# A semaphore of its own for the second message weight, and where the gate weight is waited for

**Trace summary.** The page is one execution under the profiler, slowest core; times in us unless marked ns, Lnnn a source line. Parts: engine busy times, 40 slices in busy tenths (PEclk is TensorE's granted clock), DMA queues, the critical chain, the costliest instruction groups (busy, mean ns, idle before and its releaser), DMA issues.

```text
span 1319.9 us, 25750 instructions
## 1 busy us (share of the span) xinstructions
PE 1165.1 (88%) x8142; PEld 540.8 (41%) x8142; DVE 841.2 (64%) x1562; ACT 488.8 (37%) x1044; POOL 508.2 (39%) x655
## 2 busy tenths in 40 slices
PE   6799999999999949999999999987894088999978
PEld 3333333333333324444444555544341045555544
DVE  4466666666666610263544563599999967888886
ACT  1155545455555511122221334652211044555531
POOL 1277777777777700000000000355001056777720
PEclk9899999999999969999999989989897589999989
DMA  5388788888888750300000133268427343434401
GB/s 193 137 258 259 255 259 265 273 257 257 260 258 274 241 216 9 127 0 1 0 0 0 32 111 95 49 152 195 126 80 183 64 126 69 80 72 82 81 13 70
DMA packets 210898, 180.78 MB, mean 137 GB/s; under 512 B 146079, under 2 KB 171935, under 8 KB 210818
## 3 DMA queue, kind: packets, MB, share of 16 engines
q1 hardware_dynamic: 183650, 92.96, 25.8%
q0 software_dynamic: 25920, 84.96, 20.8%
q10 hardware_dynamic: 1248, 1.91, 0.4%
HBM read 150.50 MB, written 29.27 MB: 136 GB/s over the span
## 4 chain that ended last, share of the span: by engine, by line
PE 63%; DVE 15%; DMA 11%; issue 6%; ACT 2%; POOL 2%; DVEq 0%; SPq 0%; ACTq 0%; POOLq 0%
PE psum L731 12%; DMA arena<-P_scratch,arena 8%; PE psum L800 8%; PE psum L805 8%; DVE arena L1327 5%; PE psum L974 4%; PE psum L943 4%; PE psum L829 4%; PE psum L991 4%; PE psum L960 3%; PE psum L777 3%; PE psum L707 3%; PE psum L1035 3%; PE psum L744 3%; DVE accT L1329 2%
## 5 line engine op out<-in xcount | busy, mean ns | idle before, releaser
L405 POOL DMA_INDIRECT arena<-P_scratch,arena x324 | 308.3, 951 | 112.1 <-issue 84.7
L731 PE MATMUL psum<-arena 128*128 128x512 f32 x648 | 308.9, 617 | 20.8 <-DVE arena L1122 14.1
L1122 DVE TENSOR_TENSOR arena<-psum,arena 128x512 f32<-128x512 f32 x324 | 215.2, 688 | 96.6 <-DMA arena<-P_scratch,arena 50.9
L492 ACT ACTIVATE arena<-arena 128x512 f32<-128x512 f32 x324 | 201.9, 630 | 200.3 <-DVE arena L1122 192.6
L731 PEld LDWEIGHTS psum<-arena 128*128 128x128 f32 x648 | 114.0, 191 | 218.1 <-DVE arena L1122 113.8
L414 POOL TENSOR_TENSOR arena<-arena,fixed 128x256 f32<-128x256 f32 x20 | 13.7, 686 | 381.0 <-DMA arena<-GW_scratch 333.0
L829 PE MATMUL psum<-arena,hT 128*128 128x512 f32 x280 | 126.0, 609 | 5.4 <-ACT arena L616 5.4
L800 PE MATMUL psum<-arena 128*128 128x512 f32 x240 | 108.0, 593 | 0.6 <-ACT arena L511 0.6
L805 PE MATMUL psum<-arena,hT 128*128 128x512 f32 x240 | 107.9, 592 | 0.0
L943 PE MATMUL psum<-accT,arena 64*32 64x256 f32 x1280 | 54.9, 393 | 55.2 <-DVEq L1364 53.7
L426 POOL TENSOR_TENSOR arena<-accT,arena 128x512 f32<-128x512 f32 x79 | 82.3, 1042 | 40.6 <-DVEq L1364 38.3
(11 more groups left out here) (206 smaller groups left out, 1535.0 us busy)
## 6 DMA issues: line engine op xcount, KB each, us to landing
arena<-ea_T SPq DMA_DIRECT2D x27, 768.0 KB, 6.1
arena<-P_scratch,arena POOLq DMA_INDIRECT x324, 3.8
KV_scratch<-arena SPq DMA_DIRECT2D x20, 256.0 KB, 2.7
L_scratch<-arena SPq DMA_DIRECT2D x20, 256.0 KB, 3.5
A_scratch<-arena SPq DMA_DIRECT2D x20, 256.0 KB, 4.8
arena<-KV_scratch SPq DMA_DIRECT2D x80, 64.0 KB, 1.9
accT<-X_scratch SPq DMA_DIRECT2D x80, 64.0 KB, 2.1
accT<-A_scratch SPq DMA_DIRECT2D x80, 64.0 KB, 2.1
```

The lines of the kernel that those rows point to most:

```text
L405: nc.gpsimd.indirect_dma_start(pg[:, k % PGN, :], None, P_dram, bass.IndirectOffsetOnAxis(ap=srci[:, k:k + 1], axis=0)).then_inc(landed[k ...
L492: nc.scalar.activation(rl[:, k % RLN, :], pg[:, k % PGN, :], ACT.Relu).then_inc(S["relu_ok"], 1)
L731: nc.tensor.matmul(psum[:, k % RB, :], ea[:, k // LAST % 2, (k % LAST) * TP:(k % LAST + 1) * TP], a["w1e"], start=True, stop=True).then_in ...
L1122: nc.vector.tensor_tensor(pg[:, slot, :], psum[:, k % RB, :], pg[:, slot, :], ALU.add)\
```

**Timings so far.**

- time, median of 3 runs: 1325.38 us (1324.44 to 1326.93)
- the profiled execution, its own time: 1322.01 us
- span of its records: 1319.9 us
- mean granted TensorE clock (share of full): 0.952
- TensorE matmul busy: 1165.1 us, 88% of the span
- VectorE / ScalarE / GpSimd busy: 841.2 / 488.8 / 508.2 us
- chain that ended last: TensorE 63%, VectorE 15%, DMA 11%, issue 6%

**Reference program.**

```python
m = relu(concat([h[src], edge_attr]) @ W1.T + b1) @ W2.T + b2
agg = segment_sum(m, dst, num_segments=1250)
gi = agg @ W_ih.T + b_ih          # W_ih: 1536 x 512, the gate weight of the aggregate
gh = h @ W_hh.T + b_hh            # W_hh: 1536 x 512
r = sigmoid(i_r + h_r); z = sigmoid(i_z + h_z); n = tanh(i_n + r * h_n)
h_new = (1 - z) * n + z * h       # then batch norm, and x = x + ...
x = x + ffn(layernorm(x))         # the linear-attention layer, with 4 states per head
```

**Modification.** The loads of w2 and of b2's row count on a new semaphore, w2_in. TensorE waits for that one in front of the 12 groups, and for wih_in (now 16, of wih alone) in front of the gates, beside whh_in. No load, matmul or copy is added, taken out or put in another place of its engine's order.

```diff
-            "relu_ok", "out_d", "gather_go", "wih_in", "whh_in", "vec_in",
+            "relu_ok", "out_d", "gather_go", "w2_in", "wih_in", "whh_in", "vec_in",
...
-            sp.dma_start(w2, io["w2_T"].rearrange("(k p) n -> p k n", p=128)).then_inc(S["wih_in"], 16)
+            sp.dma_start(w2, io["w2_T"].rearrange("(k p) n -> p k n", p=128)).then_inc(S["w2_in"], 16)
...
-            sp.dma_start(rows[:, :], io["b2"]).then_inc(S["wih_in"], 16)
+            sp.dma_start(rows[:, :], io["b2"]).then_inc(S["w2_in"], 16)
             sp.wait_ge(S["out_d"], 1)
             sp.dma_start(wih, io["wih_T"].rearrange("(k p) n -> p k n", p=128)).then_inc(S["wih_in"], 16)
             sp.dma_start(whh, io["whh_T"].rearrange("(k p) n -> p k n", p=128)).then_inc(S["whh_in"], 16)
...
             pe.wait_ge(S["out_d"], 1)
-            pe.wait_ge(S["wih_in"], 48)
+            pe.wait_ge(S["w2_in"], 32)
             for m_ in range(12):
...
             pe.wait_ge(S["agg_sb"], 12)
+            pe.wait_ge(S["wih_in"], 16)
             pe.wait_ge(S["whh_in"], 16)
             for t in range(NT):
```

**Effect.** Change in run time: -0.78%.

The changed kernel took 1314.79 us, the median of ten runs, against 1325.01 us for the kernel before: a ratio of 0.9922 (95% interval 0.9905 to 0.9939), that is 10.2 us less by the medians (8.1 to 12.6 by the interval).

The account below looks back on a forecast made before the run. One load, the gate weight, was taken to bound the kernel where the change acts, holding TensorE before the aggregate groups. Sum: 1325.4 - 10.2 = 1315.2 us, range 1312.5 to 1318.5.

Parts of the forecast that it names:

- The size of the term: Between edge stage and first aggregate group: TensorE's wait for the gate weight goes, so 10.2 us leave the chain.
- The new wait in front of the gates should cost nothing.: In front of the gates: groups end near 529 us, gate weight landed at 488.95, second load by about 497; no cost.
- No gain given back later: Behind the groups: no transfer tied to a fixed time returns the gain; later loads follow semaphores of work that moves along.
- The clock would give little either way: First aggregate groups: clock already 0.50 from 474 to 479 us; same warm-up expected, only earlier (5.37 us against 3.06 later).
- The way to a slower kernel: In the 12 groups: loads slow matmuls or clock stays low; at 5.37 us each, 25 us return, 1340 us; slower: 0.03.

**Why the prediction was right.**

The main cause of the 10.2 us (8.1 to 12.6) that the kernel gained is one wait. TensorE stood 10.33 us between the end of the edge stage and the first of the 12 aggregate groups (the products with W2), for a 3 MB gate weight that these groups don't read; after the change it starts 0.11 us behind the edge stage. With that wait put back alone, and the new semaphore kept, the kernel took 1324.01 us, a ratio of 0.9995 (0.9984 to 1.0007) to the kernel before.

- The size of the term. The prediction took 10.2 us, the wait, off the time before and gave 1315.2 us; 1314.79 were measured. That the two lie within 0.4 us is luck in part, since the interval of the gain spans 4.5 us. That such a wait is carried to the end at its full length was tested with other lengths: a wait of 17.71 us (both gate weights) gave a kernel 7.4 us slower than the one before, 1331.79 us, and a wait of 4.36 us (a quarter of the weight) one 6.5 us faster, 1317.91 us. From the first group to the end the traces with these two waits need 830.9 and 831.1 us, as without the wait (831.2), so all that differs lies in front of the groups.
- "The new wait in front of the gates should cost nothing." That wait is for both gate weights. They landed at 491.4 and 500.4 us and the gates began at 532.1; TensorE waited 0.6 us there, for ScalarE, as before.
- No gain given back later, as forecast, but for 0.4 us. From the first aggregate group to the end the traces need 830.8 us before and 831.2 us after, and the difference lies in the first group. The later loads are released by semaphores of the work that moved forward, so they moved with it.
- The clock would give little either way, by the prediction. The granted clock was already 0.50, the lower of its two levels (1.2 GHz), in the last microseconds of the edge stage, when TensorE had little to do, and the eight large matmuls of the first group took 5.37 us before and 5.84 after, against 3.06 at the full clock. The start at the lower clock is still paid, only earlier, and 0.5 us dearer, where the prediction expected the same. It also took for granted that the clock is down at this point. In the kernel that waited for a quarter of the weight it stood at 1.00 from 478 to 480 us, behind TensorE's last matmul of the edge stage, and at 0.50 from 481, when the edge stage had just ended; so what this term gives in other executions is not shown.
- The way to a slower kernel, that the loads would slow the matmuls beside them or the clock would stay low, did not come about: the second group took its 3.06 us at a granted clock of 1.00, with 422 GB/s of loads in flight. Nor are the loads what makes the first group slower after the change: in the kernel that waited for both weights, with no load left in flight, it took 5.71 us. Why the clock rose later in it than before is open.

The Trainium skill, "Perfetto Trace Analysis", section "Optimization Strategy", advises to find the gaps of the engine that matters, and which semaphore blocks each, and adds that the source may be worth a look for the data flow. The trace agrees that this is where the time was: the gap of 13.7 us in front of the groups was the longest on TensorE from 470 to 560 us, and the source shows that its last 10.2 us answered no need of the data.

**What to carry to other kernels.**

When several loads count on one semaphore, a wait for the full count is a wait for all of them, so look at each gap that ends on a load and ask whether the work behind it reads what the load brings. Moving such a wait gains what it lasted, where the chain that ends last runs through it and the load lands before the new place: here both gate weights had over 30 us to spare. If it lands late there, the rest of the wait may cost more than its length: with the gate weight waited for behind the first group, a pause of 3.46 us between two groups also brought the clock down and cost 6.3 us by the trace.

**What was not expected of the hardware.**

The prediction had not counted with the clock falling back between two groups; only the expectation for the experiment named it, as one of two outcomes. With the gate weight waited for behind the first group, the granted clock had just risen to the upper level, 2.4 GHz; TensorE then stood for 3.46 us, and the next group began at 0.50, the lower level (1.2 GHz), and its eight large matmuls took 5.89 us in place of 3.06. The pause of 0.6 us in front of the gates had no such effect: the clock stayed at 1.00. The Trainium skill, "TensorE: Matmul & The Clock Gate", section "HAM oscillation — how this bites in real kernels", tells of waits for data between bursts of matmuls that send the clock back to half, so that the next burst starts slowly. The trace of that run agrees: the second group was 2.83 us slower.

A fall of this kind stood in every trace, the one of the kernel before too: in front of the last products of the edge stage TensorE waits 3.9 us for ScalarE, and around the end of that wait the granted clock goes from 1.00 to 0.50. In the changed kernel (start:end, length; busy us of PE, PEld, DVE, ACT, POOL; granted clock, DMA share, GB/s):

```profile
465.00:470.00 5.00, 4.83 (x22) 2.07 (x20) 0.92 (x2) 0.03 (x1) 0.15 (x1) 1.00 0.27 93
470.00:474.00 4.00, 0.31 (x4) 0.20 (x8) 2.76 (x6) 2.52 (x4) 0.00 (x0) 0.87 0.00 0
474.00:481.00 7.00, 3.46 (x14) 1.22 (x6) 1.29 (x4) 0.60 (x1) 0.00 (x0) 0.50 0.00 1
```

No run changes the length of that wait, so that it is what sends the clock down is not shown, only that the two come together.
